# A graph network of six layers on one core: GpSimd counts the next quad's first sum at the end of step 2 instead of step 3, and keeps the rounds in registers

**Profile.** One profiled execution on the slowest core, in us unless ns is written; L12 is line 12 of the kernel. 1 busy time (PEld: TensorE's weight loads), 2 busy tenths in 40 slices (PEclk: granted clock), 3 DMA queues, 4 the chain that ended last, 5 costly groups with the idle time before them and its releaser, 6 DMA issues.

```text
span 2480.3 us, 48340 instructions
## 1 busy us (share of the span) xinstructions
PE 2247.6 (91%) x10954; PEld 1825.5 (74%) x10955; DVE 1643.3 (66%) x3191; ACT 1187.7 (48%) x2555; POOL 943.8 (38%) x1081
## 2 busy tenths in 40 slices
PE   2245999998999998988999899999999999999998
PEld 1244777787887887656888788888788888877786
DVE  8875997777998777978777544444444445665454
ACT  2344565455665555989777533333333334112222
POOL 0573745554553221675644400211401110563333
PEclk9956999999999999999999999999999999999999
DMA  7475664453855443999888854544745453896553
GB/s 251 171 272 175 191 187 132 123 155 107 230 157 153 125 148 104 261 287 277 211 204 228 211 178 162 151 125 139 217 161 161 123 147 124 266 295 191 165 164 106
DMA packets 211643, 448.59 MB, mean 181 GB/s; under 512 B 29359, under 2 KB 32231, under 8 KB 206450
## 3 DMA queue, kind: packets, MB, share of 16 engines
q1 hardware_dynamic: 152674, 308.18, 36.7%
q0 software_dynamic: 58896, 139.64, 25.2%
HBM read 279.54 MB, written 168.66 MB: 181 GB/s over the span
## 4 chain that ended last, share of the span: by engine, by line
PE 66%; DVE 12%; issue 8%; DMA 5%; ACT 5%; POOL 1%; SPq 1%; DVEq 1%; POOLq 0%; ACTq 0%
PE bank L1162 19%; PE bank L1164 19%; PE bank L1163 19%; PE bank L1128 6%; PE bank L1154 3%; DVE work L1842 2%; DMA X<-h 2%; DVE work L1847 2%; DVE work L1885 1%; DMA X<-in_x 1%; DVE xlo L1829 1%; DVE mvb L1481 1%; ACT work L1342 1%; ACT work L1331 1%; DMA XR<-in_x 1%
## 5 line engine op out<-in xcount | busy, mean ns | idle before, releaser
L1300 ACT CAST xhi<-bank 128x512 fp32r<-128x512 f32 x474 | 278.1, 587 | 656.3 <-PE bank L1128 646.2
L1885 DVE TENSOR_TENSOR work<-bank,bias 128x512 f32<-128x512 f32 x474 | 327.0, 690 | 373.8 <-PE bank L1164 366.3
L740 POOL DMA_INDIRECT G<-h,stage_i x192 | 209.4, 1091 | 682.2 <-DVE V L1944 614.6
L1829 DVE TENSOR_TENSOR xlo<-bank,xhi 128x512 fp32r<-128x512 f32 x474 | 325.5, 687 | 173.7 <-ACT xhi L1300 173.3
L1162 PE MATMUL bank<-W,xhi 128*128 128x512 f32 x948 | 400.5, 422 | 11.8 <-DVE xlo L1829 11.6
L1164 PE MATMUL bank<-W,xlo 128*128 128x512 f32 x948 | 379.3, 400 | 0.0
L1163 PE MATMUL bank<-W,xhi 128*128 128x512 f32 x948 | 378.8, 400 | 0.0
L1128 PE MATMUL bank<-ident,X 128*128 128x128 f32 x1896 | 288.0, 275 | 38.0 <-DMA X<-h 15.9
L1128 PEld LDWEIGHTS bank<-ident,X 128*128 128x128 f32 x1896 | 233.2, 141 | 117.0 <-issue 43.7
L1372 ACT CAST vhi<-bank 128x512 fp32r<-128x512 f32 x186 | 109.2, 587 | 406.6 <-PE bank L1154 406.6
L1162 PE MATMUL bank<-wspare,xhi 128*128 128x512 f32 x632 | 262.8, 416 | 6.9 <-DVE xlo L1829 6.9
(11 more groups left out here) (296 smaller groups left out, 4581.7 us busy)
## 6 DMA issues: line engine op xcount, KB each, us to landing
h<-OUT SPq DMA_DIRECT2D x395, 256.0 KB, 3.5
X<-h SPq DMA_DIRECT2D x395, 256.0 KB, 3.0
x<-Y SPq DMA_DIRECT2D x79, 256.0 KB, 5.6
XR<-x SPq DMA_DIRECT2D x79, 256.0 KB, 2.8
X<-in_x SPq DMA_DIRECT2D x10, 1024.0 KB
XR<-in_x SPq DMA_DIRECT2D x10, 1024.0 KB, 7.2
h<-G SPq DMA_DIRECT2D x10, 1024.0 KB, 4.9
h<-OUT SPq DMA_DIRECT2D x10, 1024.0 KB, 4.9
```

The source lines that it names most:

```text
L740: pool.indirect_dma_start(out=G[:, j, :], out_offset=None, in_=H[l], in_offset=bass.IndirectOffsetOnAxis(ap=stage_i[:, j:j + 1], axis=0)). ...
L1300: nc.scalar.copy(xhi[:, b, :, :].rearrange("p c k -> p (c k)"), psT[b][:, :]).then_inc(xhi_ready, count(q, j))
L1829: v.tensor_tensor(xlo[:, b, :, :].rearrange("p c k -> p (c k)"), psT[b][:, :], xhi[:, b, :, :].bitcast(F32).rearrange("p c k -> p (c k)"), ...
L1885: v.tensor_tensor(HB[:, b, :], psH[b][:, :], bias[:, l, :], ALU.add).then_inc(hb_ready, count(q, j))
```

**Old kernel.**

| | before |
|---|---|
| time, median of 3 | 2482.89 us (2479.77 to 2485.2) |
| the profiled execution's own time | 2482.01 us |
| its span in the trace | 2480.3 us |
| TensorE matmul busy | 2247.6 us (91%) |
| VectorE busy | 1643.3 us (66%) |
| ScalarE busy | 1187.7 us (48%) |
| GpSimd busy | 943.8 us (38%) |
| chain that ended last, by engine | PE 66%, DVE 12%, issue 8%, DMA 5%, ACT 5%, POOL 1% |

**Computes.**

```python
h = relu(layernorm(x))
for i in range(3):                                   # L0
    x_in = h
    agg = segment_sum(h[src], tgt) / max(count, 1)
    t = agg @ W_l[i].T + h @ W_r[i].T + b[i]
    h = relu(layernorm(t) * ln_g[i] + ln_b[i]) + x_in
x = x + h
h = relu(layernorm(x))
for l in range(3):                                   # L1
    neigh = segment_sum(h[src], dst) / max(count, 1)
    h = h @ Ws_self[l] + neigh @ Ws_neigh[l] + bs[l]
    if l != 2: h = relu(h)
return x + h
```

**Patch.** In `heavy_steps` the count of the next quad's tile 0 moves from the end of step 3 to the end of step 2, along with what stands ahead of it inside the condition on the next quad's rounds: the later rounds for slots 0 and 1, and the wait for the last sum of slot 0. The second neighbour of slot 2 stays in step 3. Of the two pairs of table reads at the top of the loop, the one for the current quad goes: two registers, set to 0 ahead of the loop, hold what the iteration before had read for its next quad.

```diff
+            rounds_kept = pool.alloc_register("rounds_kept")
+            past_kept = pool.alloc_register("past_kept")
+
             def heavy_steps(l):
 
                 if l == 0:
                     for j in range(2):
                         gather_x(qh, j)
+                pool.reg_mov(rounds_kept, 0)
+                pool.reg_mov(past_kept, 0)
                 with pool.Fori(0, nh) as h:
                     q = within(qh + h, 0, NQ - 1)
                     after = within(qh + h + 1, 1, NQ)
-                    rounds, past = rounds_of(pool, q)
+                    rounds = pool.snap(rounds_kept, min_val=0, max_val=K)
+                    past = pool.snap(past_kept, min_val=0, max_val=K * NQ)
                     rounds_too, past_too = rounds_of(pool, after)
+                    pool.reg_mov(rounds_kept, rounds_too)
+                    pool.reg_mov(past_kept, past_too)
...
                             if j:
                                 with pool.If(rounds_too > 0):
                                     second_neighbour(l, after, h + 1, j - 1, past_too)
-                                    if j == QUAD - 1:
+                                    if j == QUAD - 2:
                                         later_neighbours(l, after, (0, 1), past_too, rounds_too)
                                         sum_done(l, 0, past_too, rounds_too)
-                            if j == QUAD - 1:
+                            if j == QUAD - 2:
                                 pool.sem_inc(acc_done, 1)
-                                if l == 0:
-                                    keep_table(h + 2)
+                            if j == QUAD - 1 and l == 0:
+                                keep_table(h + 2)
                         other_work(l, q, j)
```

**Forecast.** TensorE was taken to set the pace in the heavy quads. About 1 us back in one quad, with fractions elsewhere in layer 0, made 1 to 2 us off 2482.89: 2481.5 us forecast, range 2477 to 2486 us.

**Outcome.** The kernel needs nearly the same time, 0.2% less.

The kernel after takes 2477.93 us (median of 19 runs, 2473.26 to 2481.36) where the kernel before takes 2482.36 us in runs beside it (19 runs, 2477.95 to 2488.09). The ratio is 0.998, with a 95% interval of 0.9973 to 0.9987: 4.4 us less, small, and clear of the noise. The profiled execution took 2477.06 us.

What follows compares the result with a forecast made beforehand.

Steps and rivals of the forecast that it cites:

- The moved count: Heavy quads: the count for the next quad's tile 0 never ended a VectorE wait; a step's head start finds nobody waiting.
- The turn of the loop: Top of GpSimd's heavy loop: two of four table reads go, estimated 0.8 to 1 us less per turn.
- Layer 0: One quad with a 3.58 us wait lost 1.76 us; about 1 us comes back, 1 to 2 us with fractions elsewhere.
- The step that failed: Heavy quads: TensorE sets the pace; GpSimd comes in only through the count VectorE waits for ahead of V.
- The way to the other side: GpSimd's step 2 wait for slot 0's row delays step 3's gathers: about 2493 us, held unlikely; 0.07 for slower.

**Why the prediction was right on the time and wrong on the place.**

The main cause of the 4.4 us is the two table reads that GpSimd no longer makes at the top of each turn of its heavy loop. With only the reads gone, and the count left at the end of step 3, the kernel took 2478.58 us, ratio 0.9981; with only the count moved, and all four reads kept, 2483.19 us, 0.9994, within noise of no change. The gain shows in two places. In layer 0 a count that came late held up VectorE for 3.58 us and cost a quad 1.76 us. In the last layer, where GpSimd also scatters the output, it ran so late in the second heavy quad, which has a second neighbour to add as well, that VectorE waited 3.54 us for an output buffer, and TensorE stopped for 1.95 us and then ran slowly for some 2.5 us. With the whole change in the last layer only, the kernel took 2480.13 us, 0.9986.

- **The time.** 2481.5 us was forecast as no measurable difference, in a range of 2477 to 2486 us. 2477.93 us lies near the range's lower end. The gain is three times the 1.4 us forecast, and it is measurable: its interval, 0.13 to 0.27% faster, has in its middle the 0.2% that the prediction set as the bound of a difference. That the range held the time is in part luck: the forecast added up 1 to 2 us in layer 0, and nothing in it stood for the last layer.
- **The moved count: right.** It was argued that nobody waits for the next quad's tile 0, since that count never showed as what ended a wait. After the move it still doesn't matter, and the count alone brought nothing that can be told from noise.
- **The turn of the loop: too small.** 0.8 to 1 us less was estimated from a load of 0.295 us and the register work beside it. Turns of layer 0 and of the last layer became 1.3 to 1.4 us shorter (3.98 to 2.60 us of idle time, and 2.69 to 1.40 us), where they didn't wait for something else. In the trace of the kernel before, one of the two pairs of reads in a turn of the last layer runs from 2341.1 to 2342.5 us, with loads of 0.43 and 0.29 us; the other 0.7 us are register instructions, checks and the time between them. The Trainium skill, "DMA: Bandwidth & Descriptors", section "Latency and other measured facts", gives a `tensor_load` a floor of about 600 ns. By it two of them would be an estimated 1.2 us, near to what a turn saved; but the trace has 285 ns at the least and 294 ns in the median for one load, and the measurement decides.
- **Layer 0: right place, too small.** One quad there ran 1.76 us longer than its neighbour, and about 1 us was expected back. All 1.76 us came back, as the quad went from 27.65 to 25.89 us, and with only the reads gone it took 25.90 us too. Beyond that, the layer's first heavy quad was 1.54 us shorter in the traces (24.46 to 22.92 us). TensorE's stop of 2.1 us at its first tile was followed by the lower clock in the four traces with four reads in that layer (granted clock 0.57 to 0.61 in the 4 us behind it) and not in the two without (1.00), while the stop itself was as long in all six. What the reads have to do with that, if anything, no run shows.
- **The step that failed** is the first sentence of the prediction: that GpSimd comes into TensorE's pace "only through the count that VectorE waits for ahead of V". It comes in through a second door, the output buffers that its scatters empty. The view of what VectorE waits for had it in one line of the kernel before, 3.5 us in a single wait of the addition of x for a scatter, while the prediction weighed only what ends the waits ahead of V. The sum so left out the last layer's second heavy quad, which became 3.38 us shorter in the traces.
- **The way to the other side.** The prediction named as the strongest way to a slower kernel GpSimd's new wait in step 2 for the last sum of the next quad's slot 0, which could push its gathers back. It cost little where it stands: in the first heavy quad of the last layer GpSimd's idle time from the addition to step 2's scatter is 0.48 us after against 0.30 before, and step 3's is 0.30 against 0.78.

The last layer is also a case of a stop that costs more than itself: 1.95 us of idling came with matmuls every 0.43 us instead of every 0.23 us for 2.5 us, so that the quad lost more than the stop. Of this clock the Trainium skill says ("TensorE: Matmul & The Clock Gate", section "Part 1: The HAM clock gate") that "the default state is throttled, and activity releases the throttle", with matmuls of this width every 426.7 ns at 1.2 GHz and every 215.7 ns at 2.4 GHz; the trace agrees for the lower level, and has 0.23 us at the upper one.

What stays open: how the 4.4 us divide between layer 0 and the last layer. Single traces have 3.29 us in layer 0's heavy quads and 3.38 us in the last layer's second one, with other parts of the program longer, and in both a part hangs on whether the clock fell behind a stop. In time only the last layer was measured by itself, and its interval (0.05 to 0.23% faster) is wide.

**What to carry to other kernels.**

An engine that is busy 38% of the span can be the late one in a single quad, where several of its duties meet; sum its work there, and ask of each thing that it releases, data and empty buffers alike, who waits. A single wait of 3.5 us on a buffer is worth a look even where waits a hundred times as frequent head the list: behind it TensorE stopped for 1.95 us. A value that a loop reads for its next turn can stay in a register for that turn; two reads with their checks were worth 1.3 to 1.4 us of a turn here where nothing else held the turn up, and nothing where it waited for a gather to land (layers 1, 3 and 4).

**What the runs showed of the hardware.**

The clock's fall after a stop isn't a function of the stop's length alone. At the last layer's first heavy tile TensorE stands still for 2.81 us in the kernel before and in the kernel with only the count moved. Behind it the four transposes take 1.12 us in the one and 0.66 us in the other, in the timeline of TensorE of the kernel before:

```profile
2263.69 1.12 PE L1154 MATMUL bank<-ident,V 128*128 128x128 f32 x4 [2.81 <-DVE V L1944]
```

and of the kernel with only the count moved:

```profile
2265.52 0.66 PE L1154 MATMUL bank<-ident,V 128*128 128x128 f32 x4 [2.81 <-DVE V L1944]
```

The granted clock over the stretch from 2262 to 2275 us is 0.87 of full speed in the first and 1.00 in the second. So a fall of the clock after one given stop is no sign of what a change did, and single traces can differ by it: the 1.95 us stop in the last layer was followed by slow matmuls in the kernel before, the 1.40 us stop of the kernel with the change in the last layer alone was not.
